# Text projections on the whole array: 128 features at once, then 64 features of two sequences side by side

## The edit

The features are now contracted as 128 and 64 rows. The 64-row rests of the two sequences of a pair lie in the upper and the lower half of the partitions (the last 128 columns of `hT`, `aT`, `h1T`), and the second half of each weight is stored in both halves. So a projection is one product over 128 rows for each sequence (128 columns each, or 192 where tokens are the output's rows), and two products over 64 rows in the two halves of the array, each into the PSUM bank of its sequence. The turning of the 64-row rests is now a product with the identity, not a transpose. Biases come no longer from a row of ones: ScalarE adds them as it fetches queries, keys and the GELU's input, VectorE for the last keys and the values, and GpSimd prepares the residual with the output bias. GELU becomes six activations of 256 columns, four and two, where it was three of 512. The values' fetch moves from ScalarE to VectorE. The last queries and keys are projected at the end of a step, with the last third of the feed-forward's first half. PSUM banks of the text and of the first joint steps are assigned anew; the joint part itself keeps its work.

```diff
-        wqk = sb("wqk", [KD + 1, KT, 2 * D])
-        wv = sb("wv", [KD + 1, KT, D])
-        wo = sb("wo", [KD + 1, KT, D])
-        w1 = sb("w1", [KD + 1, KT, FF])
+        wqk = sb("wqk", [128, 2, 2 * D])
+        wv = sb("wv", [128, 2, D])
+        wo = sb("wo", [128, 2, D])
+        w1 = sb("w1", [128, 2, FF])
         w2 = sb("w2", [128, FC, D])
         b2 = sb("b2", [128, D])
+        bqk = sb("bqk", [128, 3])
+        bkm = sb("bkm", [128, 2])
+        b1 = sb("b1", [128, FC])
+        bv = sb("bv", [128, D])
+        bo = sb("bo", [128, D])
+        hb = sb("hb", [128, 2, D])
...
-            weights = (("wqk", s_qk_ps), ("wv", s_v_ps), ("wo", s_wo_ps), ("ln1", s_h1b), ("w1", s_up[2]), ("w2", s_z[1]), ("ln2", s_hid))
+            weights = (("wqk", s_k4), ("wv", s_va), ("wo", s_z[0]), ("ln1", s_h1b), ("w1", s_gelu[1]), ("w2", s_z[1]), ("ln2", s_hid))
             before = {"ln2": PAIRS, "w2": 1}
-            each = {"wqk": 2}
-            landings = {"wqk": 144, "wv": 32, "wo": 32, "ln1": 32, "w1": 32, "w2": 16, "ln2": 16}
+            landings = {"wqk": 256, "wv": 80, "wo": 80, "ln1": 32, "w1": 80, "w2": 16, "ln2": 16}
+            SPLIT = ((slice(0, KD), 0, slice(0, KD), 0), (slice(KD, 128), 0, slice(0, 32), 1), (slice(0, 64), 1, slice(32, KD), 1), (slice(64, 128), 1, slice(32, KD), 1))
 
...
+            def key_bias(s):
+                pool.wait_ge(ok_w["wqk"], s + 1)
+                if not isinstance(s, int) or s:
+                    pool.wait_ge(s_qk8, s)
+                g.tensor_tensor(bkm[:], sel[:], bqk[:, 2:3].to_broadcast([128, 2]), ALU.mult).then_inc(s_bk, 1)
+
+            def residual_with_bias(y):
+                pool.wait_ge(ok_w["wo"], y + 1)
+                pool.wait_ge(s_hid, y + 1)
+                if not isinstance(y, int) or y:
+                    pool.wait_ge(s_z[0], y)
+                g.tensor_tensor(hb[:], hid[:, bass.ds(y, 1), :, :].rearrange("p o u d -> p (o u) d"), bo[:].unsqueeze(1).to_broadcast([128, 2, D]), ALU.add).then_inc(s_hb, 1)
+
...
-                a.activation(q8[:], TXT[2][:, 0:2 * T].rearrange("p (u t) -> p u t", u=2), ACT.Copy)
+                act.wait_ge(s_bk, s + 1)
+                a.activation(q8[:], banks_m[:, QUERIES, 0:T], ACT.Identity, bias=bqk[:, 0:1])
                 for j in range(2):
-                    i = a.activation(k8[:, :, j, :], TXT[2][:, 2 * T:4 * T].rearrange("p (u t) -> p u t", u=2), ACT.Copy, scale=sel[:, j:j + 1])
+                    i = a.activation(k8[:, :, j, :], banks_m[:, QUERIES, T:2 * T], ACT.Identity, bias=bkm[:, j:j + 1], scale=sel[:, j:j + 1])
                 i.then_inc(s_qk8, 1)
 
             def last_queries(s, first):
...
                 act.wait_ge(s_qk_ps, half_qk(s, 1))
                 if not first:
                     act.wait_ge(s_score, scored(s - 1, 1))
-                a.activation(q4[:], TXT[2][0:64, 0:2 * T].rearrange("p (u t) -> p u t", u=2), ACT.Copy).then_inc(s_q4, 1)
-
-            def values(s, first):
-                act.wait_ge(s_v_ps, s + 1)
-                if not first:
-                    act.wait_ge(s_pv, both(s - 1, 1))
-                a.activation(va[:, :, :, 0:HD], TXT[1][:, 0:2 * D].rearrange("p (u h d) -> p u h d", u=2, h=H), ACT.Copy).then_inc(s_va, 1)
+                a.activation(q4[:], banks_m[0:64, MLP_B, 2 * T:3 * T], ACT.Identity, bias=bqk[0:64, 1:2]).then_inc(s_q4, 1)
 
...
+            def gelu(y, c, first=False, keys=False):
                 act.wait_ge(s_up[c], y + 1)
+                if keys:
+                    act.wait_ge(s_qk_ps, half_qk(y + 2, 1))
+                    act.wait_ge(s_k4, y + 3)
                 if c == 0 and not first:
                     act.wait_ge(s_down, y)
-                a.activation(f[:, 2 * c:2 * c + 2, :], up_at(y, c).rearrange("p (c t) -> p c t", c=2), ACT.Gelu).then_inc(s_gelu[c], 1)
+                for m in range(*((0, 4), (4, FC))[c]):
+                    i = a.activation(f[:, m, :].rearrange("p (u t) -> p u t", u=2), banks_m[:, (MLP_A, MLP_B)[c], m % 4 * T:m % 4 * T + T], ACT.Gelu, bias=b1[:, m:m + 1])
+                i.then_inc(s_gelu[c], 1)
 
...
                 prob(s, 4)
-                if not last:
-                    last_queries(s + 1, False)
                 prob(s, 5)
                 if not first:
                     gelu(s - 1, 0, second)
                 prob_T(s, 4, first)
+                prob_T(s, 5, first)
+                if not last:
+                    last_queries(s + 1, False)
                 if not first:
-                    gelu(s - 1, 1)
-                prob_T(s, 5, first)
-                if not first:
-                    gelu(s - 1, 2)
+                    gelu(s - 1, 1, keys=not last)
                     a.activation(table[:], ones_row[0:1, 0:1], ACT.Exp)
 
...
-                v.tensor_copy(hT[0:KD, :, :], TXT[2][0:KD, :].rearrange("p (k t) -> p k t", k=KT)).then_inc(s_hT, 1)
+                v.tensor_copy(hT[:], TXT[2][:, 0:3 * T]).then_inc(s_hT, 1)
 
             def last_keys(s, first):
 
                 dve.wait_ge(s_qk_ps, half_qk(s, 1))
                 if not first:
                     dve.wait_ge(s_score, scored(s - 1, 1))
-                v.tensor_tensor(k4[:], TXT[2][64:128, 0:2 * T].rearrange("p (u t) -> p u t", u=2).unsqueeze(2).to_broadcast([64, 2, 2, T]),
-                                sel[64:128, :].unsqueeze(1).unsqueeze(3).to_broadcast([64, 2, 2, T]), ALU.mult).then_inc(s_k4, 1)
+                for j in range(2):
+                    i = v.tensor_scalar(k4[:, :, j, :], banks_m[64:128, MLP_B, 2 * T:3 * T], bqk[64:128, 1:2], sel[64:128, j:j + 1], ALU.add, ALU.mult)
+                i.then_inc(s_k4, 1)
+
+            def values(s, first):
+                dve.wait_ge(s_v_ps, s + 1)
+                dve.wait_ge(ok_w["wv"], s + 1)
+                if not first:
+                    dve.wait_ge(s_pv, both(s - 1, 1))
+                v.tensor_tensor(va[:, :, :, 0:HD], banks_m[:, MLP_B, 0:D].rearrange("p u (h d) -> p u h d", h=H),
+                                bv[:].rearrange("p (h d) -> p h d", h=H).unsqueeze(1).to_broadcast([128, 2, H, HD]), ALU.add).then_inc(s_va, 1)
 
...
-            def transposed(src, dst, n, done):
-
-                for k in range(KT):
-                    for u in range(2):
-                        i = t.transpose(dst[0:KD, (2 * k + u) * n:(2 * k + u + 1) * n], src[:, u, k * KD:(k + 1) * KD], ident[0:n, 0:n])
+            def transposed(src, dst, done):
+
+                for u in range(2):
+                    t.transpose(dst[:, u * T:(u + 1) * T], src[:, u, 0:128], ident[:])
+                for u in range(2):
+                    i = t.matmul(dst[64 * u:64 * u + 64, 2 * T:3 * T], src[:, u, 128:D], ident[:], start=True, stop=True)
                 i.then_inc(done, 1)
 
             def kdim(k):
                 return KD + k
+
+            def full_rows(pair, u, pieces, src):
+
+                for w, lo, at in pieces:
+                    t.matmul(banks_m[:, pair, at:at + 128][:, u, :], w[:, 0, lo:lo + 128], src[:, u * T:(u + 1) * T], start=(at == pieces[0][2]), stop=False)
+
+            def half_rows(pair, pieces, src, more=False):
+
+                for w, lo, at in pieces:
+                    for u in range(2):
+                        rows_ = slice(64 * u, 64 * u + 64)
+                        i = t.matmul(banks_m[:, pair, at:at + 128][:, u, :], w[rows_, 1, lo:lo + 128], src[rows_, 2 * T:3 * T], start=False, stop=(not more and at == pieces[-1][2]))
+                return i
+
+            def by_token(banks, src, w):
+
+                for u in range(2):
+                    t.matmul(banks[u][:, 0:D], src[:, u * T:(u + 1) * T], w[:, 0, :], start=True, stop=False)
+                for u in range(2):
+                    rows_ = slice(64 * u, 64 * u + 64)
+                    i = t.matmul(banks[u][:, 0:D], src[rows_, 2 * T:3 * T], w[rows_, 1, :], start=False, stop=True)
+                return i
 
             def project_in(s):
                 if isinstance(s, int) and s == 0:
                     pe.wait_ge(s_hid, 1)
                 else:
                     pe.wait_ge(s_pair_in, s)
-                    pe.wait_ge(s_q4, s)
-                    pe.wait_ge(s_k4, s)
-                transposed(hid[:, 0] if isinstance(s, int) and s == 0 else pair_in, TXT[2], T, s_hT_ps)
+                    pe.wait_ge(s_va, s)
+                transposed(hid[:, 0] if isinstance(s, int) and s == 0 else pair_in, TXT[2], s_hT_ps)
 
             def project_qk8(s):
 
                 pe.wait_ge(s_hT, s + 1)
                 pe.wait_ge(ok_w["wqk"], s + 1)
-                for j in range(2):
-                    for k in range(KT):
-                        i = t.matmul(TXT[2][:, j * 2 * T:(j + 1) * 2 * T], wqk[0:kdim(k), k, (0, 256)[j]:(0, 256)[j] + 128],
-                                     hT[0:kdim(k), k, :], start=(k == 0), stop=(k == 1))
-                i.then_inc(s_qk_ps, 1)
-
-            def project_qk4(s):
-
-                pe.wait_ge(s_qk8, s + 1)
```

(172 more changed lines are left out.)

65 lines of the change are left out of this document (31 added, 34 removed).

## The program it belongs to

```python
for l in range(L):                                   # L = 4, h is [8, 128, 192]
    q = heads(h @ Wq[l] + bq[l])
    k = heads(h @ Wk[l] + bk[l])
    v = heads(h @ Wv[l] + bv[l])
    a = band_attention(q, k, v, mask)                # softmax(q k^T / 4 + band mask) v
    a = a.transpose(0, 2, 1, 3).reshape(B, S, Hd)
    h = layer_norm(h + a @ Wo[l] + bo[l], ln1_s[l], ln1_b[l])
    f = jax.nn.gelu(h @ W1[l] + b1[l], approximate=False)        # 768 features
    h = layer_norm(h + f @ W2[l] + b2[l], ln2_s[l], ln2_b[l])
```

## Baseline

| what | value |
|---|---|
| time, median of 3 executions | 648.17 us (646.16 to 649.43) |
| the profiled execution: its time / its span in the trace | 654.36 us / 652.5 us |
| busy: TensorE matmul, VectorE, ScalarE, GpSimd | 90%, 56%, 55%, 27% |
| granted TensorE clock, 120 to 420 us | 1.00 |
| start of the value projection in two successive steps | 331.82 us and 356.50 us |
| TensorE waits between 330 and 374 us, total | 1.9 us, in 6 waits of 0.2 to 0.4 us |
| VectorE busy / ScalarE busy between 330 and 360 us | 20.57 us / 18.33 us of 30 |

### One profiled run, no edit

The page is one execution under the profiler, slowest core; times in us unless marked ns, Lnnn a source line. Parts: engine busy times, 40 slices in busy tenths (PEclk is TensorE's granted clock), DMA queues, the critical chain, the costliest instruction groups (busy, mean ns, idle before and its releaser), DMA issues. The chain is left out here.

```text
span 652.5 us, 16515 instructions
## 1 busy us (share of the span) xinstructions
PE 585.0 (90%) x6324; PEld 501.4 (77%) x6324; DVE 366.5 (56%) x903; ACT 361.2 (55%) x752; POOL 175.8 (27%) x235
## 2 busy tenths in 40 slices
PE   0598899999999999999999999899888999988996
PEld 0376777877877878878878878688776978876885
DVE  4574667766766766766765776755326335225131
ACT  0143657557557457466466466454765686773740
POOL 3442333433433433433333333321000100000000
PEclk9997999999999999999999999999968999997898
DMA  7950002002002001011001010000000000000000
GB/s 127 232 105 1 1 2 29 0 9 55 23 25 24 3 9 55 6 42 18 9 9 55 0 48 0 1 4 3 4 1 1 4 4 17 3 14 5 1 18 15
DMA packets 35910, 16.00 MB, mean 25 GB/s; under 512 B 24959, under 2 KB 35029, under 8 KB 35866
## 3 DMA queue, kind: packets, MB, share of 16 engines
q1 hardware_dynamic: 35482, 14.59, 9.8%
q0 software_dynamic: 384, 0.79, 1.0%
HBM read 14.37 MB, written 1.01 MB: 24 GB/s over the span
## 5 line engine op out<-in xcount | busy, mean ns | idle before, releaser
L407 POOL TENSOR_TENSOR ps<-ps,mx 128x512 f32<-128x512 f32 x96 | 100.1, 1043 | 212.2 <-DVE mx L839 212.2
L1341 PE MATMUL banks_m<-h1T,w 97*128 97x256 f32 (+1 forms) x384 | 93.2, 385 | 0.8 <-DVE h1T L914 0.8
L836 DVE TENSOR_TENSOR ps<-banks_s,mask 128x512 f32<-128x512 f32 x96 | 65.5, 682 | 49.3 <-PE banks_s L1269 49.3
L541 ACT ACTIVATE pT<-banks_s 128x512 f32<-128x512 f32 x96 | 53.9, 596 | 69.2 <-PE banks_s L1278 69.2
L1017 DVE TENSOR_REDUCE jmx<-banks_s 82x3 f32<-82x492 f32 x64 | 38.4, 659 | 74.7 <-PE banks_s L1456 74.7
L1341 PEld LDWEIGHTS banks_m<-h1T,w 97*128 97x128 f32 (+1 forms) x384 | 71.1, 192 | 10.8 <-DVE h1T L914 1.0
L535 ACT ACTIVATE ps<-ps 128x512 f32<-128x512 f32 x96 | 59.9, 627 | 22.2 <-POOL ps L407 22.1
L1351 PE MATMUL banks_m<-w,f 128*128 128x192 f32 x384 | 69.5, 332 | 0.0
L839 DVE TENSOR_REDUCE mx<-ps 128x4 f32<-128x512 f32 x96 | 65.9, 686 | 3.3
L1351 PEld LDWEIGHTS banks_m<-w,f 128*128 128x128 f32 x384 | 62.3, 191 | 4.7 <-issue 4.6
L1278 PE MATMUL banks_s<-ident,ps 128*128 128x128 f32 x384 | 57.4, 280 | 9.4 <-ACT ps L535 9.4
(11 more groups left out here) (202 smaller groups left out, 1032.1 us busy)
## 6 DMA issues: line engine op xcount, KB each, us to landing
w<-in_w SPq DMA_DIRECT2D x8, 576.0 KB, 4.0
ln<-in_ln SPq DMA_DIRECT2D x8, 192.0 KB, 3.0
jw<-in_jw SPq DMA_DIRECT2D x2, 576.0 KB
hid<-in_patches SPq DMA_DIRECT2D x1, 864.0 KB
out<-jout SPq DMA_DIRECT2D x8, 96.0 KB
wqk<-in_wqkv SPq DMA_DIRECT2D x8, 72.0 KB
wv<-in_wqkv SPq DMA_DIRECT2D x4, 144.0 KB
hid<-in_conv_w SPq DMA_DIRECT2D x1, 576.0 KB
```

The lines of the kernel that those rows point to most:

```text
L407: g.tensor_tensor(ps[i][:], ps[i][:], m, ALU.subtract).then_inc(s_centred, 1)
L541: a.activation(pT[i][:].rearrange("p r t -> p (r t)"), turned_bank(i), ACT.Copy).then_inc(s_pT, 1)
L836: v.tensor_tensor(ps[i][:].rearrange("p (u j) t -> p u j t", u=2), score_bank(i).rearrange("p (u j t) -> p u j t", u=2, j=2), m, ALU.add). ...
L1341: i = t.matmul(up_at(y, c)[:, q * 2 * T:(q + 1) * 2 * T], w1[0:kdim(k), k, m * 128:(m + 1) * 128], h1T[0:kdim(k), k, :], start=(k == 0), s ...
```

## A guess before measuring

TensorE set the pace, with ScalarE's chain before the next scores nearly as long. Of 2.0 us saved per step about 0.4 us would reach the end, over 15 steps 6 us: 642 us, range 628 to 655.

## Measured

Run time went up by 11.5%.

The changed kernel takes 721.05 us (719.6 to 726.68) where the kernel before takes 647.34 us on the same chip: 1.115 times as long, with a 95% interval of 1.108 to 1.122. It is 73.7 us slower; the profiled executions differ by 66.1 us (718.6 us against 652.5 us of span; the one before the change was a slower one, 654.36 us).

A forecast was written before the change was run, and what follows sets the result against it.

The forecast's parts named there:

- the sum of 15 equal steps: Text part: about 0.4 us of the 2.0 us saved per step reaches the end, times 15 steps, 6 us.
- the 2.0 us saved on TensorE: Projections per step: 10.6 us become 5.3 us full-high plus about 3.2 us of half-high pairs, 2.0 us saved.
- strongest way to a slower kernel: Step's turn: last keys hold VectorE and GELU back, 0.5 us per step, 656 us; slower by over 0.5%: chance 0.24.
- 0.6 of their time in sequence: TensorE's half-high products side by side: about 0.6 of their cost in sequence, from about 1.1 against 1.7 us.
- the forecast's 3.2 us for the half-high pairs: Projections of a step: half of the 6,144 columns run as half-high pairs, about 3.2 us.
- Their replacement about the same: Turning of the features: the four transposes take 0.60 us, and what replaces them about as long.
- ScalarE's chain before the next scores: Second layer-norm transpose to next scores: chain stays near 9 us, TensorE's work falls from 8.8 to about 7.3 us.

## Review

### Why the prediction was wrong

The forecast was 642 us (628 to 655), a gain of 6 us; the measured time is 721.05 us, a loss of 74 us. The main cause is the order of work on two engines that do no products. **On GpSimd, the next step's key bias stands ahead of the centring of the scores (the subtraction of the rows' maxima) and waits at every layer's end for weights that have only begun to load; on VectorE, the second layer norm stands behind a wait for the last keys.** With the key bias put behind the first four centrings, the layer norm ahead of the last keys, and nothing else changed ("both queues in order" below), the kernel takes 671.45 us: the two are 50 of the 74 us. The steps of the forecast that failed are the sum of 15 equal steps, which had nothing for the layer's end; the wait at the step's turn, left out of the sum; and the 2.0 us saved on TensorE, of which the projections kept 0.6 us while the turning of the features took 0.8 us more.

Point by point:

- **The layer's end: the step that was left out.** The forecast took one steady step 15 times. The change gives the weights' arrival a second reader: before, only TensorE's projection waited for the query and key weights, in the middle of a step; now GpSimd's key bias does, at the step's start. The load starts when the last keys are fetched, now at the step's turn instead of some 5 us before it, and the key bias was computed 12.4 us after that, so TensorE stood for 10.61 us at the end of a layer, and such steps took 37 us. With the key bias alone put behind the first four centrings they took 26.4 to 27.7 us, and the kernel 690.14 us: 31 us from one line's place in a queue.

- **The turn of the step: named, but only as the other side, and too small.** The forecast's strongest way to a slower kernel was that the last keys, now projected last, hold VectorE back for 0.5 us per step, 656 us in all. The cause is the right one. The size was off, because VectorE's second layer norm in the queue behind it was not followed on to the mask, the centring and the exp: TensorE waited 1.56 us there, and then ran in many steps for some 3 us at 1.2 GHz. With the layer norm put ahead, ordinary steps fell from 27.5 to 25.53 us; the kernel took 707.27 us with this alone, 14 us less, and 671.45 us against 690.14 us, 19 us less, where the key bias was moved too.

- **"2.0 us saved" per step on TensorE: wrong, nothing is left of it.** Half-high products side by side were to cost 0.6 of their time in sequence. The ratio came from the scores of the last heads, 1.13 us against 1.90 us. Its working does not come out as written: less 0.4 us these are 0.7 and 1.5 us, not 1.1 and 1.7; but from one group's start to the next's the trace before has 1.06 and 1.73 us, and the ratio is that of these. The products do lie fully side by side, a pair every 0.11 us. What was missed is a fixed price of about 0.2 us for each change of the array between full-high and divided work. The scores' four pairs, 0.216 us apart, make 0.86 of the 1.06 us, half of 1.73 us; the remaining 0.2 us are one such price. So the forecast's 3.2 us for the half-high pairs, against half of 5.3 us, left only about 0.55 us for changes, less than three of them. The Trainium skill, TensorEngine Tiling (Array Packing), Key Properties, says that changing the tiling mode drains TensorE, and gives no time; the trace agrees, with 0.20 us between products where 0.11 us is usual. A number for it comes from the kernel with both queues in order and six more changes of the array per step, the products the same: its steps took 26.71 us instead of 25.53 us, 0.197 us for each change. Read off the code, a step had 5 such changes before and has 20 after: 15 x 0.2 = 3.0 us by estimate, against a quarter of the projections' 10.6 us, 2.65 us. In the start times, the projections as a whole gained, but only some 0.6 us; from the first projection of queries and keys to the next scores, TensorE's own time fell from 8.8 to 8.4 us, where 7.3 us was forecast:

| TensorE, one step at clock 1.00, us | before | changed, both queues in order |
|---|---|---|
| turning 192 features of two sequences, three times | 1.36 | 2.16 |
| first queries and keys | 1.74 | 1.73 |
| values, output projection | 2.82 | 2.84 |
| feed-forward's first half, last queries and keys | 6.33 | 5.69 |
| waits of 0.1 us and more | 0.93 | 1.33 |
| the whole step | 24.68 | 25.53 |

(From one group's start to the next's, with idle times over 0.1 us taken out of the groups; some 0.3 us of the difference lie in neighbouring groups, mostly where the array changes.)

- **"Their replacement about the same" for the transposes: wrong.** Four transposes took 0.44 us; two transposes and two half-wide products take 0.68 to 0.74 us, with two changes of shape each time. Three times per step this is 0.80 us, more than the projections gain.

- **ScalarE's chain before the next scores: about right in size, but not the limit.** TensorE was to wait for it at each step, so that only 0.4 of the 2.0 us would be gained. From the last exp to the next scores it was to stay as it was; it grew from 4.05 to 4.54 us. TensorE's waits for it came to 0.8 us in the whole kernel. Two other waits took their place: the feed-forward's second sequence has to wait for the first keys to be fetched from its bank, 0.55 us in nearly every step; and with both queues in order TensorE waits 0.78 us instead of 0.25 us for VectorE's attention output. Neither was taken out in a run.

With both queues in order the kernel is still 21.7 us slower than before by the medians (671.45 against 649.77 us on the same chip), 14.4 us by the profiled executions. In the profiles, the steps account for 11.7 us of this: 444.21 - 65.04 us from the first to the last weighing of the values, against 427.67 - 60.17 us. The start accounts for 4.9 us: in the changed kernel's trace the DMA of the mask is issued at 16.26 us instead of 11.10 us, behind 21 weight DMAs instead of 11, and VectorE begins the first layer norm 3.6 us later. This was read from the traces and not tested. The joint part took 2 us less in these two profiles. The 7 us between medians and profiles lie within the spread of single times (before: 646 to 655 us; here: 668.9 to 678.21 us, the profiled one being the fastest).

### What to carry to other kernels

When a change lets another engine read a buffer that is loaded anew in the loop, follow that engine's queue: whatever stands behind the new wait waits for the DMA too, and a steady step does not show it. When a result comes later than it did, move what doesn't need it ahead of its consumer on every engine. Count the changes between full and divided use of the array before counting the columns that side-by-side products save: here a pair of float32 products of 128 columns saved 0.22 us (two instructions, 0.11 us each), and a group of pairs between full-high work cost two changes, 0.4 us, so that by this estimate a group of one pair loses and one of two just breaks even.

### What the runs showed of the hardware that was not expected

- A change between full-high and half-high (or half-wide) products costs about 0.2 us on TensorE: it shows as 0.20 us to the first instruction and 0.21 to 0.22 us to the second, instead of 0.11 us each. Products over 96 rows next to full-high transposes showed no such gap: before, four transposes took 0.44 us to the start of the 96-row products, 0.11 us each.
- After a wait of 1.56 us the granted clock was 0.50 to 0.53 for 3 us (330.3 to 333.3 us of the changed kernel), the lower level of 1.2 GHz. With the key bias alone moved the steps looked at each had a wait of 1.4 us, and some kept a clock of 1.00 (26.43 us) where others fell to 0.94 (27.7 us). With waits of at most 0.78 us, once both queues were in order, the steps looked at kept 1.00.
- ScalarE's fetch of 128x256 from PSUM took 0.38 us as a copy, 0.47 us with a bias per partition, 0.48 us with a scale per partition and 0.56 us with both.
- Issuing DMAs has its own time: the 12 for the query and key weights took SyncE's queue 7.67 us, and the four for their biases 2.96 us.
